# Slot lists of a top-2 mixture of experts: one-hots per choice of a token in place of per expert

## Chip, cores and metric

The kernel runs on 1 core of one Trainium2 chip. The metric is the device time of one execution in microseconds (us); the profile adds the span that the hardware profiler saw.

## The reference

The kernel computes one decoder layer on `x` of 8 x 256 tokens of width 256: a Mamba block, a cross attention, and a block made of a causal attention and a mixture of experts. Only the last part matters here, cut to its core:

```python
def _moe(x, gate, w1, w2, w3):                  # 2048 tokens, 4 experts, TOP_K = 2, HIDDEN = 768
    xf = x.reshape(-1, D)
    probs = softmax(xf @ gate)
    w, idx = top_k(probs, 2)
    w = w / sum(w, axis=-1)
    comb = einsum('nk,nke->ne', w, one_hot(idx, 4))
    for e in range(4):
        h = silu(xf @ w1[e]) * (xf @ w3[e])
        out = out + comb[:, e:e + 1] * (h @ w2[e])
```

Every token goes to exactly two experts, with a weight for each.

## The kernel before

Four groups of 512 tokens pass through three stages each (Mamba, cross attention, attention). At the end of the third, a group's rows are stored to `out` (the residual) and, normed, to `normed_rows` in DRAM. The fourth group's stage also sends for the experts' weights. After that comes `stage_experts`, the last stage, which the diff touches.

**The lists.** A token is a partition p and a tile t of `NT` = 16 (token = 128 t + p). The experts' work is cut into `SLOTS` = 35 slots of 128 tokens; a slot belongs to one expert, and `SW` = 36 is that number made even. For each token and expert VectorE works out a rank (`rank`: how many experts are better), `sel` (rank under 1.5), the weights `comb`, and from TensorE's counts a position in the expert's queue; its low 7 bits are a row (`rowf`), the rest plus the expert's `begin` the slot (`slotf`, 0 for a position outside the expert's slots). Tokens that did not choose the expert get positions behind those that did (`off`), so they fill its last slot with weight 0. Then lines 1983 to 1994 run once per expert: `in_slot`, a one-hot over 36 slots for 16 tiles (576 elements), `in_row`, a one-hot over 128 rows (2048 elements), and three products `marks` of `in_slot` with the token's number, the high part and the low part of its weight (576 elements each). TensorE adds `in_row` transposed times `marks` over 16 tiles and 4 experts (line 1806, 64 matmuls of 108 columns) in one bank, `LIST`: row by slot, the token's number and its weight in two parts. `in_row` and `marks` have two buffers, hence the wait for `lists_ready` from the third expert on. VectorE then copies the weights to `ws` and the numbers, with those for slots past the last, to `ids` (lines 2002 to 2005), and raises `slots_ready`.

**The slots.** GpSimd waits for `slots_ready` (line 1777), gathers the first three slots' rows by `ids` (line 1774), makes low parts of weights (line 1768) between later gathers, and adds each slot's result to `out` by a scatter (line 1790). TensorE turns a slot's rows (line 1815), multiplies with the up weights in split precision (three matmuls per product, lines 98 to 100), turns the hidden rows (line 1842) and multiplies with the down weights. ScalarE makes the high parts of the weights (line 1890) ahead of all this, rounds `comb` among them (line 1893), and then serves the slots with `x_high`, the tanh and the hidden rows. VectorE's own low parts of weights (line 1926) stand behind `slots_ready` in its order, followed by its part of each slot.

**Order.** Each engine's order is written out by hand; there is no planner. `Chain` gives VectorE waits on itself: `then` only counts, `sync` waits for all counted, `link` is both.

Of the kernel before, what the change touches and what calls it, by code (L numbers as in the profile page):

```python
# [6 lines left out]
F32 = mybir.dt.float32  # L7
I32 = mybir.dt.int32
FR = mybir.dt.float32r
ALU = mybir.AluOpType  # L10
ACT = mybir.ActivationFunctionType
AX_X = mybir.AxisListType.X

P = 128
# [27 lines left out]
NE, HID = 4, 3 * D  # L42
# [12 lines left out]
NT = TOK // P  # L55
SLOTS = 2 * NT + NE - 1
SW = SLOTS + SLOTS % 2
# [1637 lines left out]
def stage_experts(nc, ctx, I, K, W, RAW, normed_rows, out, at_stage, ps, s, stored):  # L1695

    with ExitStack() as own:
        def sb(name, shape, dt=F32):
            return own.enter_context(nc.sbuf_tensor("e_" + name, shape, dt))
# [7 lines left out]
        iota, tok, left = (tables[:, c - C_N:c - C_N + n] for c, n in ((C_IOTA, P), (C_TOK, NT), (C_LEFT, NT)))  # L1707
        lg = K["logits"]
        ex, rank, tmp, sel, comb, cum, pos, off = (sb(n, [P, NT, NE]) for n in "ex rank tmp sel comb cum pos off".split())
# [5 lines left out]
        rowf, slotf = sb("rowf", [P, NT, NE]), sb("slotf", [P, NT, NE])  # L1715
        tiles_i, tiles, begin = sb("tiles_i", [P, NE], I32), sb("tiles", [P, NE]), sb("begin", [P, NE + 1])
        ch_, cl_ = sb("comb_high", [P, NT, NE], FR), sb("comb_low", [P, NT, NE], FR)
        idf, ws, past = sb("idf", [P, SW]), sb("ws", [P, SW]), sb("past", [P, SW])
        ids, which = sb("ids", [P, SW], I32), sb("which", [P, SW], I32)
# [3 lines left out]
        with ExitStack() as lists:  # L1723
            in_row, in_slot, marks = (lists.enter_context(nc.sbuf_tensor("e_" + n, shape, dt)) for n, shape, dt in
                                      (("in_row", [P, 2, NT, P], FR), ("in_slot", [P, NT, SW], F32),
                                       ("marks", [P, 2, NT, 3 * SW], FR)))
        xh, xl = sb("xh", [P, 2, KD, P], FR), sb("xl", [P, 2, KD, P], FR)
# [7 lines left out]
        LG, SUMS, LIST = ps[7], ps[6], ps[5]  # L1735
# [58 lines left out]
        def _(pe):  # L1794
# [3 lines left out]
            chosen = sel[:].rearrange("p t e -> p (t e)")  # L1798
# [4 lines left out]
            for e in range(NE):  # L1803
                pe.wait_ge(s["positions_ready"], e + 1)
                for t in range(NT):
                    ins = pe.matmul(LIST[:, 0:3 * SW], in_row[:, e % 2, t], marks[:, e % 2, t], start=e == t == 0,
                                    stop=e == NE - 1 and t == NT - 1)
                ins.then_inc(s["lists_ready"], 1)
# [72 lines left out]
        def _(act):  # L1881
# [7 lines left out]
            for i in range(len(PIECES)):  # L1889
                act.activation(piece(wh, i), piece(RAW, i), ACT.Copy).then_inc(s["weights_high"], 1)  # L1890
                if i == 5:
                    act.wait_ge(s["chosen"], 2)
                    act.activation(ch_[:], comb[:], ACT.Copy).then_inc(s["weights_rounded"], 1)
# [26 lines left out]
        def _(dve):  # L1920
            ch = Chain(dve, s["chain"])
# [7 lines left out]
            for r in run:  # L1929
# [19 lines left out]
                                     op0=ALU.mult, op1=ALU.mult).then_inc(s["chosen"], 1)  # L1949
            dve.wait_ge(s["tables_in"], 16)  # L1950
# [22 lines left out]
            ch.then(dve.tensor_copy(slotf[:], slot_i[:]))  # L1973
            for e in range(NE):
                ch.link(dve.tensor_tensor(begin[:, e + 1:e + 2], begin[:, e:e + 1], tiles[:, e:e + 1], ALU.add))
# [3 lines left out]
            shape = [P, NT, SW]  # L1979
            numbers = iota[:, 1:SW + 1]  # L1980
            dve.wait_ge(s["weights_rounded"], 1)
            ch.link(dve.tensor_tensor(cl_[:], comb[:], ch_[:].bitcast(F32), ALU.subtract))
            for e in range(NE):
                if e >= 2:
                    dve.wait_ge(s["lists_ready"], e - 1)
                ch.then(dve.tensor_tensor(in_slot[:], numbers.unsqueeze(1).to_broadcast(shape),
                                          slotf[:, :, e].unsqueeze(2).to_broadcast(shape), ALU.is_equal))
                ch.link(dve.tensor_tensor(in_row[:, e % 2], iota.unsqueeze(1).to_broadcast([P, NT, P]),  # L1988
                                          rowf[:, :, e].unsqueeze(2).to_broadcast([P, NT, P]), ALU.is_equal))
                for i, v in enumerate((tok, ch_[:, :, e].bitcast(F32), cl_[:, :, e].bitcast(F32))):  # L1990
                    ch.then(dve.tensor_tensor(marks[:, e % 2, :, i * SW:(i + 1) * SW], in_slot[:],  # L1991
                                              v.unsqueeze(2).to_broadcast(shape), ALU.mult))
                ch.sync()
                dve.sem_inc(s["positions_ready"], 1)
# [5 lines left out]
            ch.then(dve.tensor_scalar(past[:], numbers, begin[:, NE:NE + 1], tok[:, 0:1], ALU.is_ge, ALU.mult))  # L2000
            dve.wait_ge(s["lists_ready"], NE)
# [3 lines left out]
            ch.link(dve.tensor_copy(ids[:], idf[:]))  # L2005
# [71 lines left out]
         "positions_ready lists_ready slots_ready weights_high weights_low_by_pool weights_low_by_vector "  # L2077
# [112 lines left out]
```

## Time and profile before

| | |
|---|---|
| median of 3 runs | 1335.28 us (1331.49 to 1336.55) |
| the profiled execution | 1328.2 us |
| its span | 1326.4 us |
| PE (TensorE) busy | 1145.7 us, 86% |
| DVE (VectorE) busy | 886.0 us, 67% |
| ACT (ScalarE) busy | 696.0 us, 52% |
| POOL (GpSimd) busy | 376.5 us, 28% |
| mean granted clock of PE | 0.943 |

How to read it: the busy shares are means over stages with different limits, and the stage of the experts, from about 1009 us on, is a small part with a limit of its own. So the rows further on are of that stage: the chain of waits says what the end hangs on, the timeline of an engine gives single instructions, and the stretches give busy times and the granted clock (1.00 is 2.4 GHz, 0.50 is 1.2 GHz).

### The profile page before, as it was taken

Reading aid. Unit: us, or ns where it says so; the run is one execution under the profiler, and the core shown is the slowest. Engines: PE = TensorE matmul, PEld = TensorE weight load, DVE = VectorE, ACT = ScalarE, POOL = GpSimd, SP = SyncE. Lnnn points to the kernel's source line nnn. Section 1 sums busy time; section 2 is a strip of 40 time slices with the busy share of each in tenths; the row PEclk is TensorE's granted clock in tenths of the full one; section 3 lists DMA queues with packets and bytes.
Section 4 is the critical chain, followed back from the end, with each engine's and each line's share of the span. In section 5 each row is a group of like instructions: output and inputs, shape, how many; then the busy total and the mean of one; then the engine's idle time right before and its main releaser. Section 6 shows DMA issues by size and latency. Waiting matters only on the chain. (4 is left out here: it accounts for less than half of the span.)

```text
span 1326.4 us, 24036 instructions
## 1 busy us (share of the span) xinstructions
PE 1145.7 (86%) x7686; PEld 930.1 (70%) x7686; DVE 886.0 (67%) x2743; ACT 696.0 (52%) x1803; POOL 376.5 (28%) x453
## 2 busy tenths in 40 slices
PE   5888988889899888889987889898874689999997
PEld 3676776657677666677776657677763568888886
DVE  5776857767585687676756767675687865555554
ACT  4737828653585484547728563683675123323322
POOL 2305512040143201214421040242200383333332
PEclk9898998989999898999999989899897599999999
DMA  7016500010562001026400010661701012212221
GB/s 261 1 41 149 130 18 1 1 64 1 120 152 49 17 2 64 1 62 148 109 17 1 8 57 3 149 142 43 285 2 35 12 22 40 41 33 41 36 38 24
DMA packets 45768, 80.29 MB, mean 61 GB/s; under 512 B 8560, under 2 KB 18288, under 8 KB 45136
## 3 DMA queue, kind: packets, MB, share of 16 engines
q1 hardware_dynamic: 37488, 69.19, 19.4%
q0 software_dynamic: 6720, 9.18, 4.2%
q8 instruction: 66, 1.08, 0.3%
q10 hardware_dynamic: 1440, 0.39, 0.1%
q14 instruction: 54, 0.44, 0.1%
HBM read 28.01 MB, written 8.78 MB: 28 GB/s over the span
## 5 line engine op out<-in xcount | busy, mean ns | idle before, releaser
L869 POOL TENSOR_TENSOR b_pp<-b_pp,b_rc 128x512 f32<-128x512 f32 x128 | 133.0, 1042 | 248.1 <-DVE b_rc L1090 248.1
L1051 ACT ACTIVATE b_pp<-b_pp,b_nm 128x256 f32<-128x256 f32 x256 | 127.9, 501 | 37.5 <-DVE b_nm L1084 36.4
L1084 DVE CUSTOM_DVE_ANT_0 b_pp<-bank,mask 128x256 f32<-128x256 f32 x256 | 97.9, 421 | 60.3 <-PE bank L915 59.4
L1602 DVE CUSTOM_DVE_ANT_0 c_pp<-bank,const 128x128 f32<-128x128 f32 (+1 forms) x256 | 79.7, 354 | 49.9 <-PE bank L1356 48.8
L1904 ACT ACTIVATE e_th<-bank 128x512 f32<-128x512 f32 x35 | 21.0, 601 | 153.8 <-PE bank L100 153.8
L1790 POOL DMA_INDIRECT out<-e_ys,e_ids x35 | 56.4, 1612 | 144.9 <-DVE e_ys L2033 144.8
L98 PE MATMUL bank<-e_up_low,e_xh 128*128 x210 | 90.1, 429 | 7.7 <-DVE e_xl L206 6.1
L913 PE MATMUL bank<-k_low_twice,b_qst 128*128 128x256 f32 x256 | 74.0, 312 | 14.7 <-DMA b_qst<-b_ql 13.1
L1365 PE MATMUL bank<-const,c_pp 128*128 128x128 f32 x384 | 68.6, 292 | 18.7 <-ACT c_pp L1523 11.8
L100 PE MATMUL bank<-e_up_high,e_xh 128*128 x210 | 84.3, 401 | 0.0
L99 PE MATMUL bank<-e_up_high,e_xl 128*128 x210 | 83.7, 399 | 0.0
L927 PE MATMUL bank<-const,b_pp 128*128 128x128 f32 x512 | 78.3, 276 | 2.7 <-POOL b_pp L869 2.7
L195 PE MATMUL bank<-identr 128*128 128x512 f32 x184 | 54.9, 450 | 28.9 <-PEq L775 16.1
L2016 DVE SCALAR_TENSOR_TENSOR e_th<-e_th,bank 128x512 f32<-128x512 f32 x70 | 38.7, 554 | 59.5 <-ACT e_th L1904 52.4
L913 PEld LDWEIGHTS bank<-k_low_twice,b_qst 128*128 128x128 f32 x256 | 49.8, 194 | 36.6 <-issue 16.2
L939 PE MATMUL bank<-b_pt,b_va 128*64 128x256 f32 x512 | 69.4, 392 | 1.5 <-issue 1.5
L1293 POOL TENSOR_TENSOR c_heads<-c_prod,c_heads 128x256 fp32r<-128x256 f32 x16 | 11.7, 733 | 203.7 <-ACT c_heads L1505 203.7
L915 PE MATMUL bank<-b_kst,b_qst 128*128 128x256 f32 x256 | 67.5, 286 | 0.0
L651 DVE SCALAR_TENSOR_TENSOR a_cv<-bank,taps,a_cv 128x510 f32<-128x510 f32 (+2 forms) x72 | 53.5, 746 | 20.7 <-ACT a_cv L582 19.0
L195 PEld LDWEIGHTS bank<-identr 128*128 128x128 f32 x184 | 38.4, 217 | 39.2 <-issue 16.8
L1523 ACT ACTIVATE c_pp<-c_pp,c_nm 128x256 f32<-128x256 f32 x128 | 64.9, 507 | 0.0
L1365 PEld LDWEIGHTS bank<-const,c_pp 128*128 128x128 f32 x384 | 44.8, 147 | 28.2 <-ACT c_pp L1523 22.0
(415 smaller groups left out, 3615.7 us busy)
## 6 DMA issues: line engine op xcount, KB each, us to landing
b_kst<-b_kh SPq DMA_DIRECT2D x128, 128.0 KB, 2.3
k_low_twice<-b_kl SPq DMA_DIRECT2D x128, 128.0 KB, 2.3
b_qst<-b_ql SPq DMA_DIRECT2D x64, 128.0 KB, 2.4
raw_up<-in_w SPq DMA_DIRECT2D x4, 768.0 KB, 10.1
raw_down<-in_w SPq DMA_DIRECT2D x4, 768.0 KB, 11.9
XN<-in_x SPq DMA_DIRECT2D x5, 512.0 KB, 3.2
context<-in_ctxT SPq DMA_DIRECT2D x4, 512.0 KB, 5.6
mask<-in_mask SPq DMA_DIRECT2D x4, 512.0 KB, 6.4
```

Of the source, the lines that this page charges most:

```text
L98: pe.matmul(out, ah, bl, start=start, stop=False)
L99: pe.matmul(out, al, bh, start=False, stop=False)
L100: return pe.matmul(out, ah, bh, start=False, stop=stop)
L195: pe.matmul(bank[:].rearrange("p (a b) -> p a b", b=P), K["identr"][:], K["identr"][:].unsqueeze(1).to_broadcast([P, GN // P, P]), start=T ...
L869: pool.tensor_tensor(pp[:, n % PB], pp[:, n % PB], rc[:, n % PB].unsqueeze(2).to_broadcast([P, QT, S]), ALU.mult).then_inc(s["probs_normal ...
L913: pe.matmul(out, qst[:, j % 2, hp, tokens(b, qt)], klst[j % 2][:, hp, b * S:(b + 1) * S], start=True, stop=False)
L927: ins = pe.transpose(T2[n % 2][:, kt * S + qt * P:kt * S + (qt + 1) * P], pp[:, n % PB, qt, kt * P:(kt + 1) * P], ident)
L939: ins = pe.matmul(O2[u % 2][rows, 0:S], va[:, b * QT + kt, 2 * j + hp, :], pt[:, hp, kt * S:(kt + 1) * S], start=kt == 0, stop=kt == QT - 1)
L1051: act.activation(pp[:, n % PB, qt, :], pp[:, n % PB, qt, :], ACT.Exp, bias=nm[:, n % PB, qt:qt + 1], scale=-1.0, accum_out=sums[:, n % PB, ...
L1084: dve.tensor_tensor_reduce(out=pp[:, n % PB, qt, :], in0=S2[n % 2][:, qt * S:(qt + 1) * S], in1=mask[:, b * QT + qt, :], scale=-1.0, scala ...
L1365: ins = pe.transpose(TB[n % 2][:, i * P:(i + 1) * P], pp[:, n % PB, i * P:(i + 1) * P], ident)
L1602: dve.tensor_tensor_reduce(out=pp[:, n % PB, w], in0=SB[n % 3][:, w], in1=causal[:, (QT - 1 - qt) * P:QT * P], scale=-AD ** -0.5, scalar=3 ...
```

## The change

The lists are made per choice (first or second expert of the token) and no longer per expert. VectorE makes `choice`, a one-hot of the rank for ranks 0 and 1, and picks from `comb`, `rowf` and `slotf` the values of the chosen expert (`picked`, a product and a sum over 4 experts each). ScalarE rounds the picked weights, and waits for `picked` in place of the second `chosen`. For each choice, in two halves of 8 tiles, VectorE makes the same five tensors as before over the half's tiles; each choice has its own buffer, so that the waits for `lists_ready` go. TensorE adds 8 matmuls per half.

Fillers no longer come from all tokens. For an expert with a single slot (`single`), the tokens of the last two tiles that did not choose it fill it, by `pad_slot`, `pad_row` and `pad_marks` over 2 tiles and 4 experts and 8 matmuls of 36 columns. Elsewhere a filler takes the token of the same row in the slot ahead: token numbers are listed plus one (`tok1`), 0 means empty, and three operations on `fill` put the neighbour's number there and take the one away again.

```diff
@@ TensorE
-            for e in range(NE):
-                pe.wait_ge(s["positions_ready"], e + 1)
-                for t in range(NT):
-                    ins = pe.matmul(LIST[:, 0:3 * SW], in_row[:, e % 2, t], marks[:, e % 2, t], start=e == t == 0,
-                                    stop=e == NE - 1 and t == NT - 1)
-                ins.then_inc(s["lists_ready"], 1)
+            for c in range(2):
+                for half in range(2):
+                    pe.wait_ge(s["positions_ready"], 2 * c + half + 1)
+                    for t in range(half * NT // 2, (half + 1) * NT // 2):
+                        pe.matmul(LIST[:, 0:3 * SW], in_row[:, c, t], marks[:, c, t], start=c == t == 0, stop=False)
+            pe.wait_ge(s["positions_ready"], 5)
+            for t in range(2):
+                for e in range(NE):
+                    ins = pe.matmul(LIST[:, 0:SW], pad_row[:, t, e], pad_marks[:, t, e], start=False, stop=t == 1 and e == NE - 1)
+            ins.then_inc(s["lists_ready"], 1)
@@ ScalarE
-                    act.wait_ge(s["chosen"], 2)
-                    act.activation(ch_[:], comb[:], ACT.Copy).then_inc(s["weights_rounded"], 1)
+                    act.wait_ge(s["picked"], 1)
+                    act.activation(ch_[:], picked[:, 0], ACT.Copy).then_inc(s["weights_rounded"], 1)
@@ VectorE, behind comb
+            for c in range(2):
+                ch.then(dve.tensor_scalar(choice[:, :, c], rank[:], float(c), None, ALU.is_equal))
+            ch.sync()
+            dve.wait_ge(s["chosen"], 2)
+            ch.link(dve.tensor_tensor(pick[:], choice[:], comb[:].unsqueeze(2).to_broadcast([P, NT, 2, NE]), ALU.mult))
+            dve.tensor_reduce(picked[:, 0], pick[:], AX_X, ALU.add).then_inc(s["picked"], 1)
...
+            ch.then(dve.tensor_scalar(tok1[:], tok, 1.0, None, ALU.add))
+            ch.then(dve.tensor_scalar(single[:], tiles[:], 1.5, None, ALU.is_lt))
...
+            ch.link(dve.tensor_tensor(pads[:], slotf[:, NT - 2:NT], single[:].unsqueeze(1).to_broadcast([P, 2, NE]), ALU.mult))
+            ch.then(dve.scalar_tensor_tensor(out=pads[:], in0=rank[:, NT - 2:NT], scalar=1.5, in1=pads[:], op0=ALU.is_gt, op1=ALU.mult))
+            for i, x in ((1, rowf), (2, slotf)):
+                ch.link(dve.tensor_tensor(pick[:], choice[:], x[:].unsqueeze(2).to_broadcast([P, NT, 2, NE]), ALU.mult))
+                ch.link(dve.tensor_reduce(picked[:, i], pick[:], AX_X, ALU.add))
             dve.wait_ge(s["weights_rounded"], 1)
...
-            for e in range(NE):
-                if e >= 2:
-                    dve.wait_ge(s["lists_ready"], e - 1)
-                ch.then(dve.tensor_tensor(in_slot[:], numbers.unsqueeze(1).to_broadcast(shape),
-                                          slotf[:, :, e].unsqueeze(2).to_broadcast(shape), ALU.is_equal))
-                ch.link(dve.tensor_tensor(in_row[:, e % 2], iota.unsqueeze(1).to_broadcast([P, NT, P]),
-                                          rowf[:, :, e].unsqueeze(2).to_broadcast([P, NT, P]), ALU.is_equal))
-                for i, v in enumerate((tok, ch_[:, :, e].bitcast(F32), cl_[:, :, e].bitcast(F32))):
-                    ch.then(dve.tensor_tensor(marks[:, e % 2, :, i * SW:(i + 1) * SW], in_slot[:],
-                                              v.unsqueeze(2).to_broadcast(shape), ALU.mult))
-                ch.sync()
-                dve.sem_inc(s["positions_ready"], 1)
+            for c in range(2):
+                for half in range(2):
+                    some = slice(half * NT // 2, (half + 1) * NT // 2)
+                    shape = [P, NT // 2, SW]
+                    ch.then(dve.tensor_tensor(in_slot[:, some], numbers.unsqueeze(1).to_broadcast(shape),
+                                              picked[:, 2, some, c].unsqueeze(2).to_broadcast(shape), ALU.is_equal))
+                    ch.link(dve.tensor_tensor(in_row[:, c, some], iota.unsqueeze(1).to_broadcast([P, NT // 2, P]),
+                                              picked[:, 1, some, c].unsqueeze(2).to_broadcast([P, NT // 2, P]), ALU.is_equal))
+                    for i, v in enumerate((tok1[:, some], ch_[:, some, c].bitcast(F32), cl_[:, some, c].bitcast(F32))):
+                        ch.then(dve.tensor_tensor(marks[:, c, some, i * SW:(i + 1) * SW], in_slot[:, some],
+                                                  v.unsqueeze(2).to_broadcast(shape), ALU.mult))
+                    ch.sync()
+                    dve.sem_inc(s["positions_ready"], 1)
+            shape = [P, 2, NE, SW]
+            ch.link(dve.tensor_tensor(pad_slot[:], numbers.unsqueeze(1).unsqueeze(1).to_broadcast(shape),
+                                      pads[:].unsqueeze(3).to_broadcast(shape), ALU.is_equal))
+            ch.then(dve.tensor_tensor(pad_row[:], iota.unsqueeze(1).unsqueeze(1).to_broadcast([P, 2, NE, P]),
+                                      rowf[:, NT - 2:NT].unsqueeze(3).to_broadcast([P, 2, NE, P]), ALU.is_equal))
+            ch.then(dve.tensor_tensor(pad_marks[:], pad_slot[:], tok1[:, NT - 2:NT].unsqueeze(2).unsqueeze(3).to_broadcast(shape), ALU.mult))
+            ch.sync()
+            dve.sem_inc(s["positions_ready"], 1)
...
-            dve.wait_ge(s["lists_ready"], NE)
+            dve.wait_ge(s["lists_ready"], 1)
...
-            ch.link(dve.tensor_copy(ids[:], idf[:]))
+            ch.then(dve.tensor_scalar(fill[:, 0:1], idf[:, 0:1], -1.0, None, ALU.add))
+            ch.link(dve.scalar_tensor_tensor(out=fill[:, 1:SW], in0=idf[:, 1:SW], scalar=0.0, in1=idf[:, 0:SW - 1],
+                                             op0=ALU.is_equal, op1=ALU.mult))
+            ch.link(dve.scalar_tensor_tensor(out=fill[:, 1:SW], in0=fill[:, 1:SW], scalar=-1.0, in1=idf[:, 1:SW],
+                                             op0=ALU.add, op1=ALU.add))
+            ch.link(dve.tensor_copy(ids[:], fill[:]))
```

## Rows read from the trace of the kernel before

**Rows 1.** Chain of waits, last stage: start us, us, what, count

```profile
1041.32 2.10 DVE e_marks L1991 x3
1043.53 3.68 PE bank L1806 x16
...
1048.32 4.43 DMA e_xg<-normed_rows,e_ids
...
1054.86 7.32 DVE e_down_low L1926
```

**Rows 2.** Timeline of ACT: start us, us, what, count, idle before and its releaser

```profile
1029.02 1.47 ACT L1890 ACTIVATE e_down_high<-raw_down 128x1536 fp32r<-128x1536 f32 x1
```

**Rows 3.** Timeline of POOL, its first instruction in this stage

```profile
1048.32 2.61 POOL L1774 DMA_INDIRECT e_xg<-normed_rows,e_ids  x1 [49.50 <-DVEq L2006]
```

**Rows 4.** Stretches: length, busy by engine, granted clock, DMA share, GB/s

```profile
1038.33:1043.57 5.24, 3.66 (x17) 3.49 (x17) 5.05 (x6) 0.00 (x0) 0.00 (x0) 0.50 0.00 0
...
1055.00:1058.20 3.20, 3.20 (x8) 2.53 (x9) 3.20 (x1) 0.24 (x1) 3.20 (x2) 0.50 0.00 0
1058.20:1061.24 3.04, 3.04 (x14) 2.15 (x12) 3.04 (x1) 1.26 (x4) 2.88 (x2) 0.95 0.00 0
...
1063.50:1065.90 2.40, 0.00 (x1) 0.01 (x1) 2.37 (x7) 0.00 (x0) 2.40 (x1) 0.88 0.19 55
1065.90:1068.50 2.60, 2.60 (x6) 2.03 (x7) 2.60 (x2) 0.00 (x0) 2.60 (x2) 0.50 0.02 6
...
1098.70:1105.90 7.20, 7.20 (x46) 6.30 (x45) 4.07 (x9) 2.27 (x6) 2.56 (x2) 1.00 0.23 39
```

**Rows 5.** Timeline of DVE ahead of the lists

```profile
1015.67 0.20 DVE L1944 TENSOR_SCALAR e_sel<-e_rank 128x64 f32<-128x64 f32 x1
...
1016.57 0.23 DVE L1948 SCALAR_TENSOR_TENSOR e_comb<-e_tmp,e_sm 128x64 f32<-128x64 f32 x1
1016.90 0.23 DVE L1953 TENSOR_TENSOR e_off<-e_sel,e_tables 128x64 f32<-128x64 f32 x1
...
1017.50 0.23 DVE L1957 COPY e_run<-bank 128x64 f32<-128x64 f32 x1
...
1020.51 0.74 DVE L1975 TENSOR_TENSOR e_begin<-e_begin,e_tiles 128x1 f32<-128x1 f32 x4
...
1022.35 0.23 DVE L1982 TENSOR_TENSOR e_comb_low<-e_comb,e_comb_high 128x64 fp32r<-128x64 f32 x1 [0.45 <-ACT e_comb_high L1893]
```

**Rows 6.** Timeline of DVE, the first of four experts' lists

```profile
1022.61 0.76 DVE L1986 TENSOR_TENSOR e_in_slot<-e_tables,e_slotf 128x576 f32<-128x576 f32 x1
1023.29 2.29 DVE L1988 TENSOR_TENSOR e_in_row<-e_tables,e_rowf 128x2048 fp32r<-128x2048 f32 x1
1025.61 0.76 DVE L1991 TENSOR_TENSOR e_marks<-e_in_slot,e_tables 128x576 fp32r<-128x576 f32 x1
...
1026.95 0.75 DVE L1991 TENSOR_TENSOR e_marks<-e_in_slot,e_comb_low 128x576 fp32r<-128x576 f32 x1
1027.85 0.76 DVE L1986 TENSOR_TENSOR e_in_slot<-e_tables,e_slotf 128x576 f32<-128x576 f32 x1
```

**Rows 7.** Timeline of DVE behind the lists

```profile
1043.57 0.24 DVE L1995 TENSOR_SCALAR e_whichf<-e_tables,e_begin 128x36 f32<-128x36 f32 x1
...
1047.23 0.20 DVE L2002 COPY e_ws<-bank 128x36 f32<-128x36 f32 x1 [2.41 <-PE bank L1806]
1047.46 0.19 DVE L2003 TENSOR_TENSOR e_ws<-e_ws,bank 128x36 f32<-128x36 f32 x1
1047.57 0.18 DVE L2004 TENSOR_TENSOR e_idf<-e_past,bank 128x36 f32<-128x36 f32 x1
1047.79 0.18 DVE L2005 CAST e_ids<-e_idf 128x36 int32<-128x36 f32 x1
```

**Rows 8.** Timeline of PE, two of the gate's matmuls of 4 columns

```profile
1011.66 0.35 PE L98 MATMUL bank<-gate_low,c_parts 128*128 128x4 f32 x1
1011.88 0.35 PE L99 MATMUL bank<-gate_high,c_parts 128*128 128x4 f32 x1
```

More of the change, by code:

```diff
@@ L1716, in stage_experts @@
         tiles_i, tiles, begin = sb("tiles_i", [P, NE], I32), sb("tiles", [P, NE]), sb("begin", [P, NE + 1])
-        ch_, cl_ = sb("comb_high", [P, NT, NE], FR), sb("comb_low", [P, NT, NE], FR)
+        choice, pick, picked = sb("choice", [P, NT, 2, NE]), sb("pick", [P, NT, 2, NE]), sb("picked", [P, 3, NT, 2])
+        ch_, cl_ = sb("comb_high", [P, NT, 2], FR), sb("comb_low", [P, NT, 2], FR)
         idf, ws, past = sb("idf", [P, SW]), sb("ws", [P, SW]), sb("past", [P, SW])
+        fill, tok1, single, pads = sb("fill", [P, SW]), sb("tok1", [P, NT]), sb("single", [P, NE]), sb("pads", [P, 2, NE])
         ids, which = sb("ids", [P, SW], I32), sb("which", [P, SW], I32)
@@ L1726, in stage_experts @@
                                        ("marks", [P, 2, NT, 3 * SW], FR)))
+            pad_row, pad_slot, pad_marks = (lists.enter_context(nc.sbuf_tensor("e_" + n, shape, dt)) for n, shape, dt in
+                                            (("pad_row", [P, 2, NE, P], FR), ("pad_slot", [P, 2, NE, SW], F32),
+                                             ("pad_marks", [P, 2, NE, SW], FR)))
         xh, xl = sb("xh", [P, 2, KD, P], FR), sb("xl", [P, 2, KD, P], FR)
@@ L1978, in _ @@
             ch.link(dve.tensor_tensor(slotf[:], slotf[:], tmp[:], ALU.mult))
-            shape = [P, NT, SW]
             numbers = iota[:, 1:SW + 1]
-            dve.wait_ge(s["weights_rounded"], 1)
-            ch.link(dve.tensor_tensor(cl_[:], comb[:], ch_[:].bitcast(F32), ALU.subtract))
-            for e in range(NE):
-                if e >= 2:
-                    dve.wait_ge(s["lists_ready"], e - 1)
-                ch.then(dve.tensor_tensor(in_slot[:], numbers.unsqueeze(1).to_broadcast(shape),
-                                          slotf[:, :, e].unsqueeze(2).to_broadcast(shape), ALU.is_equal))
-                ch.link(dve.tensor_tensor(in_row[:, e % 2], iota.unsqueeze(1).to_broadcast([P, NT, P]),
-                                          rowf[:, :, e].unsqueeze(2).to_broadcast([P, NT, P]), ALU.is_equal))
-                for i, v in enumerate((tok, ch_[:, :, e].bitcast(F32), cl_[:, :, e].bitcast(F32))):
-                    ch.then(dve.tensor_tensor(marks[:, e % 2, :, i * SW:(i + 1) * SW], in_slot[:],
-                                              v.unsqueeze(2).to_broadcast(shape), ALU.mult))
-                ch.sync()
-                dve.sem_inc(s["positions_ready"], 1)
@@ new lines, in _ @@
+            dve.wait_ge(s["weights_rounded"], 1)
+            ch.link(dve.tensor_tensor(cl_[:], picked[:, 0], ch_[:].bitcast(F32), ALU.subtract))
+            for c in range(2):
[11 more added lines that the diff above has]
+                    dve.sem_inc(s["positions_ready"], 1)
@@ L1999, in _ @@
             ch.then(dve.tensor_copy(which[:], whichf[:]))
-            ch.then(dve.tensor_scalar(past[:], numbers, begin[:, NE:NE + 1], tok[:, 0:1], ALU.is_ge, ALU.mult))
-            dve.wait_ge(s["lists_ready"], NE)
+            ch.then(dve.tensor_scalar(past[:], numbers, begin[:, NE:NE + 1], tok1[:, 0:1], ALU.is_ge, ALU.mult))
+            dve.wait_ge(s["lists_ready"], 1)
             ch.link(dve.tensor_copy(ws[:], LIST[:, SW:2 * SW]))
@@ L2076 @@
 SEM_E = ("tables_in logits_ready logits_copied logits_shifted gate_exp chain chosen counted weights_rounded "
-         "positions_ready lists_ready slots_ready weights_high weights_low_by_pool weights_low_by_vector "
+         "picked positions_ready lists_ready slots_ready weights_high weights_low_by_pool weights_low_by_vector "
          "gathered_0 gathered_1 gathered_2 x_turned x_high x_low up_first up_last up_mid first_tanh last_tanh "
```

## The prediction

> **What bounds the kernel now.** I read the chain of waits first, around the last stage, because the diff touches nothing else. It runs on VectorE through the building of the four experts' lists (the last three products of expert 3 at 1041.32), then on TensorE through that expert's 16 list matmuls, then through the gather of the first slot's rows, and then through VectorE's low part of a down weight [rows 1]. So each microsecond by which the token numbers `ids` are ready earlier should pull the rest ahead. Three things could void that: other work that the first slots need and that doesn't move, a cover that ends later, and TensorE's clock. Other work: ScalarE's last high part of a weight starts at 1029.02 and takes 1.47, so all are done at 1030.5, 17 us before `ids` [rows 2]; GpSimd sat 49.5 us until VectorE's release of `slots_ready` (line 2006), and its gathers, its low parts and all scatters stand behind that wait in its order [rows 3]; VectorE's low parts stand behind it too. SP has only the wait for the end. All of them move with it. Behind this stage TensorE is busy 7.20 of 7.20 us in a slot's length [rows 4], so nothing absorbs an earlier start. The profiled execution took 1328.2 us, of which 1326.4 are its span and 1.8 lie around it; the median shown, 1335.28, is 7.1 above it. I take the difference worked out on the trace from the median.
>
> **Prices per instruction.** On VectorE a two-tensor operation on 64, 576 and 2048 elements takes 0.23, 0.76 and 2.29 us [rows 5, 6]. They lie on one line: 1.04 ns an element and 0.16 fixed. Hence 128 elements cost 0.29, 288 cost 0.46 and 1024 cost 1.22. One that nothing waits for lets the next start some 0.08 before its end (1022.61 to 1023.29 for 0.76); a `link` adds 0.03 behind the end (1023.29 to 1025.61 for 2.29); the end of a group with its `sync` and `sem_inc` takes 0.90 for 0.75 [rows 6]. Small ones go at 0.11 unlinked (1047.46 to 1047.57) and 0.22 linked (1047.57 to 1047.79) [rows 7].
>
> **Ahead of the lists, added.** (a) Behind `comb`: two compares (2 x 0.11, then a `sync`), the product of 128 elements (linked, 0.33) and its reduction (unlinked, 0.20). `comb` starts at 1016.57, so they put `off` at 1017.58 for 1016.90, +0.68. The copy of the counts at 1017.50 stood 0.2 behind what VectorE alone needed (0.26 + 0.14 behind 1016.90), waiting for TensorE's counts; that wait goes, and +0.48 is left. (b) `tok1` and `single`, ahead of the four `begin` sums at 1020.51: +0.17. (c) Behind the last `slotf`: two small operations on 8 elements (0.19 + 0.08), and twice a product and a reduction of 128 elements, all linked (4 x 0.325): +1.57. VectorE was free for `cl_` at 1021.9 and sat 0.45 for ScalarE's rounding until 1022.35 [rows 5]. That wait was a cover: the additions of 2.22 put `cl_` at 1024.16, ScalarE's rounding ended at 1022.25 and isn't moved (it now waits for `picked`, which is there at 1017.7), and 0.41 of the 2.22 is hidden. The first list operation starts at 1024.39 for 1022.61: **+1.78**.
>
> **The lists.** Before, one expert takes 5.24 (1022.61 to 1027.85), four 20.96, up to 1043.57 [rows 6, 7]. After, a half of a choice has 8 tiles: 0.38 + 1.25 + 0.37 + 0.37 + 0.61 = 2.98, four of them 11.92. The pads add 0.49 + 1.14 + 0.61 = 2.24. Together 14.16: **-6.80**. With +1.78, VectorE is through at 1038.55 for 1043.57, -5.02. Bounds: if sixteen short runs of 36 or 128 in a half cost as their row for sixteen does, this is exact to 0.1; were the four-deep patterns of the pads twice as dear, it would be 2.2 less. No row shows such a pattern, but the products of 16 x 36 and 16 x 128 keep to the line, so I take the line.
>
> **Behind the lists.** TensorE's 16 list matmuls of the last expert start at 1043.53 and VectorE reads them at 1047.23: 3.70, of which 16 x 0.213 are steps and 0.29 the end. VectorE sat 2.41 of it [rows 1, 7]. Now 8 pad matmuls of 36 columns are left. The gate's matmuls of 4 columns step at 0.21 too at this clock (1011.66 to 1011.88) [rows 8], as do those of 108, so 36 columns lie between two equal rows: 8 x 0.213 + 0.29, less 0.05 for the shorter last one, 1.95. The 8 matmuls of each half take 1.7 to 1.9 and fit under the next 2.98 (and under the pads' 2.24). The five operations for `which` and `past` take 1.24 from 1038.55 and end before 1040.5, so TensorE stays last: `ws` at **1040.5 for 1047.23, -6.78**. The tail adds three operations for `fill`: 0.08 + 0.22 + 0.22: **+0.52**. Sum: **-6.26 us at `slots_ready`**. The removed waits for `lists_ready` cost nothing before, since 3.66 of matmuls lay under 5.24 of VectorE.
>
> **A rule against the change.** The sum above has 18 more instructions than before, all on VectorE. The row shows that an unlinked one overlaps its follower by 0.08 [rows 6]. The Trainium skill (VectorE: DVE Perf Modes, section "The DRAIN you can't avoid") has it that the next operation doesn't start until the pipe is empty, and advises fewer operations. By it the 8 unlinked additions would cost their whole durations, 8 x 0.08, an estimate of 0.6 more, so a gain of 5.6 and 1329.7, inside the second rival below. The trace doesn't agree with it here, and the sum goes by the rows.
>
> **After `slots_ready`.** The gather's issue (2.61, its first [rows 3]), its landing, the transposes and the low parts follow in the same order at the same distances. VectorE and GpSimd hinder each other in the first slots (7.32 for the down piece on the chain [rows 1]), but both move together. The slots hold the same tokens in the same rows. Fillers repeat other rows in gathers and scatters of the same size. 35 slots stay. I take nothing for this: 0, with -1 to +1 as bounds.
> So: 1328.2 - 6.3 = 1321.9 for such an execution, and 1335.28 - 6.3 = **1329.0** for the median.
>
> **Rivals.**
> *The clock helps.* The granted clock was 0.50 from the first list matmul to past 1055; it rose in the stretch behind 1058.2, and fell again close to 1065.9 (0.88 in the stretch before it) [rows 4]. It did not rise in bursts of 3.66 followed by 1.6 of idleness. The new half and the pads make a stretch of 4.1 with a gap of 0.4 in it; at half the step of 0.213 the 8 pad matmuls would save 0.8. And if the shift of 6.3 us keeps the clock up past 1065.9, six matmuls come at half the step, 1.3 less. The Trainium skill (TensorE: Matmul & The Clock Gate, "What's actually happening") says that sustained activity releases the throttle; the rise behind 1058.2 agrees. Against: the 36 columns are light work, and 5 us of idleness follow. Time: 1335.28 - 6.3 - 1.3 = 1327.7.
> *Small operations cost more.* The strided picks, the products over runs of 4 and the pads run off the line: 18 instructions by 0.1 more each, 1.8, hence 1330.8. The 64-element rows with broadcasts lie on the line, which speaks against it.
> *Something unmoved takes over.* The first slots wait for weights: 1335. For it only speaks that low parts are late in the first slots; but they stand behind `slots_ready`.
> *The clock hurts (slower than before).* TensorE comes to the first slot at another phase and stays at 1.2 GHz for more slots than the one that did in part. A slot of 7.20 takes up to 7.20 more. It decides from the point where one whole slot more is slow (7.2 against 6.3); with two it is 1335.28 - 6.3 + 14.4 = 1343.4. Against: the second rise came soon behind the 2.60 of its burst's slow start, and a slot further on has no idle time in which the clock could fall [rows 4].
>
> **Chances.** Forecast as worked out 0.55, the clock helps 0.20, small operations cost more 0.17, unmoved work 0.05, the clock hurts 0.03. A measurement of this kernel tells about 0.5%, 6.7 us, from no change; the bound is 1328.6, only 0.4 below my forecast. Of the forecast's 0.55 I give 0.22 to its lower side, of the helping clock 0.19, of the others 0.01: faster 0.42. Slower 0.03, the rest 0.55. The three times shown spread over 5 us, so a median wanders by 2. The range goes from 1324.5 (both gains of the clock, 2.1, and the wandering) to 1333.0 (small operations, and the wandering).
>
> **What would show it.** On VectorE's timeline: `off` 0.7 later; `cl_` without idle time ahead of it, near 1024; in_row of 1024 elements at 1.22 four times, the same for the pads; a half every 2.98. On TensorE 32 list matmuls in four batches and 8 pad matmuls. The copy of `ws` some 1.95 behind the release of the pads, and `slots_ready` 6.3 before its old place. From there to the end the distance must be the old 278 us. It is wrong if the halves take over 3.3, if the last wait is VectorE's and not TensorE's, or if the distance behind `slots_ready` changes by over 2 us.

## The result: faster by 0.8%, and more than the lists give

The changed kernel takes 1322.17 us (median of 5, 1319.3 to 1327.26) against 1332.19 for the kernel before in the same measurement. The ratio is 0.9923, with a 95% interval of 0.9902 to 0.9944: 10 us less, where 6.3 were forecast. The time lies 2.3 us under the range that was given, so the forecast had the direction and missed the size. It subtracted from 1335.28, the median of three executions of the kernel before; the median of five is 3.1 lower, and that is a part of the distance to the forecast's 1329.0. Two later timings of the changed kernel, unchanged, gave 0.9894 [0.9875, 0.9914] and 0.9911 [0.9890, 0.9933].

The page of the changed kernel (busy us, share of the span, count):

```profile
span 1325.4 us, 24008 instructions
...
PE 1146.5 (86%) x7662; PEld 931.9 (70%) x7662; DVE 882.4 (67%) x2761; ACT 696.5 (53%) x1803; POOL 377.1 (28%) x453
```

This execution took 1327.26 us, the slowest of its five. Its span is only 1.0 below that of the kernel before, so whoever compares the two pages finds no gain. The stages ahead of the experts have the same code in both kernels and differ from one execution to the next: `e_mx`, the first operation behind the gate's logits, starts at 1021.97 here and started at 1012.70 before; in ten other profiled executions of kernels with the lists of before and the same earlier stages it starts anywhere from 1013.77 to 1018.94. So the readings below go by stretches that begin and end inside the last stage, not by spans. Where the first of them begins (VectorE), before and after:

```profile
1012.70 0.22 DVE L1933 TENSOR_REDUCE e_mx<-logits 128x16 f32<-128x64 f32 x1 [3.66 <-ACT logits L1883]
```

```profile
1021.97 0.22 DVE L1942 TENSOR_REDUCE e_mx<-logits 128x16 f32<-128x64 f32 x1 [5.33 <-ACT logits L1892]
```

VectorE's timeline of the changed kernel, from the additions ahead of the lists to the second half:

```profile
1026.64 0.29 DVE L1964 TENSOR_REDUCE e_picked<-e_pick 128x32 f32<-128x128 f32 x1
1026.85 0.21 DVE L1968 TENSOR_TENSOR e_off<-e_sel,e_tables 128x64 f32<-128x64 f32 x1
...
1033.06 0.29 DVE L2001 TENSOR_REDUCE e_picked<-e_pick 128x32 f32<-128x128 f32 x1
1033.38 0.19 DVE L2003 TENSOR_TENSOR e_comb_low<-e_picked,e_comb_high 128x32 fp32r<-128x32 f32 x1
1033.61 0.46 DVE L2008 TENSOR_TENSOR e_in_slot<-e_tables,e_picked 128x288 f32<-128x288 f32 x1
1033.99 1.22 DVE L2010 TENSOR_TENSOR e_in_row<-e_tables,e_picked 128x1024 fp32r<-128x1024 f32 x1
1035.24 0.46 DVE L2013 TENSOR_TENSOR e_marks<-e_in_slot,e_tok 128x288 fp32r<-128x288 f32 x1
...
1036.58 0.46 DVE L2008 TENSOR_TENSOR e_in_slot<-e_tables,e_picked 128x288 f32<-128x288 f32 x1
```

These answer [rows 5, 6]: 0.29 for 128 elements, 0.46 for 288, 1.22 for 1024, a half every 2.97, and no idle time ahead of `e_comb_low`. The pads and the end of the lists (VectorE), with TensorE's two last batches:

```profile
1045.49 0.46 DVE L2018 TENSOR_TENSOR e_pad_slot<-e_tables,e_pads 128x288 f32<-128x288 f32 x1
1045.99 1.23 DVE L2020 TENSOR_TENSOR e_pad_row<-e_tables,e_rowf 128x1024 fp32r<-128x1024 f32 x1
1047.13 0.45 DVE L2022 TENSOR_TENSOR e_pad_marks<-e_pad_slot,e_tok 128x288 fp32r<-128x288 f32 x1
1047.73 0.24 DVE L2025 TENSOR_SCALAR e_whichf<-e_tables,e_begin 128x36 f32<-128x36 f32 x1
...
1049.62 0.20 DVE L2032 COPY e_ws<-bank 128x36 f32<-128x36 f32 x1 [0.65 <-PE bank L1816]
...
1050.70 0.18 DVE L2040 CAST e_ids<-e_fill 128x36 int32<-128x36 f32 x1
```

```profile
1045.46 1.96 PE L1812 MATMUL bank<-e_marks,e_in_row 128*128 128x108 f32 x8 [1.02 <-DVEq L2016]
1047.69 1.90 PE L1816 MATMUL bank<-e_pad_marks,e_pad_row 128*128 128x36 f32 x8 [0.28 <-DVEq L2024]
```

For [rows 7] it came as forecast: VectorE waits 0.65 in place of 2.41, still for TensorE, and the copy of `ws` comes 1.93 behind the start of the pad matmuls (forecast 1.95).

Where the stretch ends (GpSimd), after:

```profile
1051.24 2.61 POOL L1779 DMA_INDIRECT e_xg<-normed_rows,e_ids  x1 [44.81 <-DVEq L2041]
```

GpSimd's first gather is issued at 1051.24, so 29.27 behind `e_mx`; before it was 35.62, from 1012.70 to 1048.32 [rows 3]. That is 6.35 less for 6.26 forecast.

What was not forecast is further on. The starts of ScalarE's first tanh of three slots in a row, before and after:

```profile
1192.91 0.60 ACT L1904 ACTIVATE e_th<-bank 128x512 f32<-128x512 f32 x1 [4.24 <-PE bank L100]
1200.10 0.60 ACT L1904 ACTIVATE e_th<-bank 128x512 f32<-128x512 f32 x1 [4.24 <-PE bank L100]
1207.28 0.60 ACT L1904 ACTIVATE e_th<-bank 128x512 f32<-128x512 f32 x1 [4.24 <-PE bank L100]
```

```profile
1194.16 0.60 ACT L1913 ACTIVATE e_th<-bank 128x512 f32<-128x512 f32 x1 [4.11 <-PE bank L100]
1201.22 0.60 ACT L1913 ACTIVATE e_th<-bank 128x512 f32<-128x512 f32 x1 [4.11 <-PE bank L100]
1208.28 0.60 ACT L1913 ACTIVATE e_th<-bank 128x512 f32<-128x512 f32 x1 [4.11 <-PE bank L100]
```

A slot takes 7.06 us in place of 7.19, though not an instruction in it was touched. From the fourth slot's tanh to the 35th's there are 31 slots: 222.81 before, 218.87 after, 3.9 us. It is TensorE that steps faster (a group of TensorE between 1100 and 1300 us, busy us, mean ns of one), before and after:

```profile
L99 PE MATMUL bank<-e_down_high,e_hl 128*128 x168 | 47.3, 282 | 0.0
```

```profile
L99 PE MATMUL bank<-e_down_high,e_hl 128*128 x171 | 47.2, 276 | 0.0
```

A slot's 18 down matmuls, from their first start to the next instruction's, take 2.12 us before and 2.04 after, the first six up matmuls 1.41 and 1.37; the other two groups of six up matmuls stay at 1.46 to 1.48. The granted clock was 1.00 in both.

### The profile page after: what moved, and what is told of

Its sections match the earlier page's. It is cut to its first block and busy times, and to the rows that moved or that the text cites. A ratio compares the mean times of both kernels' runs of the same rounds, so it can differ in the third digit from the quotient of the medians.

```text
span 1325.4 us, 24008 instructions
## 1 busy us (share of the span) xinstructions
PE 1146.5 (86%) x7662; PEld 931.9 (70%) x7662; DVE 882.4 (67%) x2761; ACT 696.5 (53%) x1803; POOL 377.1 (28%) x453
## 3 DMA queue, kind: packets, MB, share of 16 engines
q8 instruction: 66, 1.08, 0.3%
q10 hardware_dynamic: 1440, 0.39, 0.2%
## 5 line engine op out<-in xcount | busy, mean ns | idle before, releaser
L195 PE MATMUL bank<-identr 128*128 128x512 f32 x184 | 58.1, 470 | 28.9 <-PEq L775 16.1
```

The source lines that it names most:

```text
L195: pe.matmul(bank[:].rearrange("p (a b) -> p a b", b=P), K["identr"][:], K["identr"][:].unsqueeze(1).to_broadcast([P, GN // P, P]), start=T ...
```

## The experiments

**The question.** Two theories for the shorter slot. *Placement*: the change lays seven new small tiles ahead of `xg` and makes two smaller, 1440 bytes per partition in all, so `xg`, `xh`, `xl`, `th`, `p3`, `hh`, `hl` and `ys` start elsewhere in SBUF (`hh` at 196352 and not 194912), and TensorE's reads depend on that. *Execution*: the slot's length differs by itself, or comes with the fillers' order or the clock's phase.

The table has what the profiled executions gave: the stretch from `e_mx` to the first gather (column "lists"), a slot's length (the mean over 31), and the down matmuls' block, all in us; the last column is the measured ratio to the kernel before with its interval, where it was timed.

| kernel | lists | slot | down block | ratio |
|---|---|---|---|---|
| before | 35.62 | 7.19 | 2.12 | |
| changed | 29.27 | 7.06 | 2.04 | 0.9923 [0.9902, 0.9944] |
| e1 before, 32 bytes ahead of xg | 35.73 | 7.17 | 2.04, 2.12, 2.11 in turn | 1.0001 [0.9988, 1.0014] |
| e2 changed, 32 bytes ahead of xg | 29.25 | 7.17 | 2.10 | 0.9934 [0.9919, 0.9949] |
| e3 before, 32 bytes ahead of hh | 35.21 | 7.17 | 2.12 | 1.0005 [0.9993, 1.0017] |
| e4 before, 64 bytes ahead of xg | 35.21 | 7.22 | 2.13 | 1.0009 [0.9995, 1.0023] |
| e5 changed, xg and all behind it at the addresses of before | 29.26 | 7.19 | 2.12 | 0.9950 [0.9934, 0.9965] |
| e6 before, xg and all behind it at the changed addresses | 35.56 | 7.06 | 2.04 | 0.9964 [0.9951, 0.9978] |
| e7 changed again | 29.27 | 7.06 | 2.04 | 0.9894 [0.9875, 0.9914] |
| e8 before again | 35.23 | 7.19 | 2.12 | 0.9995 [0.9981, 1.0009] |
| e9 before, 1440 bytes ahead of xh | 35.65 | 7.16 | 2.13 | |
| e10 before, xg alone moved | 35.20 | 7.19 | 2.12 | |
| e11 before, 1440 bytes ahead of hh | 35.21 | 7.11 | 2.04 | |
| e12 changed, all tiles on 64 bytes | 29.23 | 7.17 | 2.05, 2.12, 2.12 in turn | 0.9961 [0.9945, 0.9978] |
| e13 before without later gathers | 36.16 | 7.19 | 2.12 | |
| e14 before without scatters | 35.22 | 7.19 | 2.12 | |
| e15, e16 changed, whole choices | 29.04, 29.03 | 7.06 | 2.04 | 0.9917 [0.9895, 0.9940] |
| e17 changed again | 29.26 | 7.06 | 2.04 | 0.9911 [0.9890, 0.9933] |

**First guess: multiples of 64.** The old `hh` starts 32 bytes past a multiple of 64, the new one on it. Four kernels moved the tiles by 32 or 64 bytes. The edit of e1, e2 and e4 (there with 16 words):

```diff
+        gap = sb("gap", [P, 8])
         xg = sb("xg", [P, 3, D])
```

> The kernel before, with 32 unused bytes per partition laid ahead of xg, and nothing else changed: xg, the lists, xh, xl, th, p3, hh, hl and ys start 32 bytes later. In the kernel before they start 32 bytes past a multiple of 64 in SBUF; the new tiles of the change (1440 bytes) put them on a multiple of 64. Theory of placement: the step of the down matmuls falls from 0.118 to 0.113 us, a slot's length from 7.19 to 7.06 us, and the time by 34 x 0.127 = 4.3 us against the kernel before; slots_ready stays where it was. Rival (the shorter slot comes with the new order of the fillers, with the shifted phase of the clock, or from execution to execution): the slot's length stays 7.19 and the time is unchanged within 1 us.

> The changed kernel with 32 unused bytes per partition ahead of xg, so that the slots' tiles start 32 bytes past a multiple of 64 again, as before the change. Theory of placement: a slot takes 7.19 us again and the time is 4.3 us above the changed kernel, so 6 us below the kernel before (the forecast's 6.3, the lists alone). Rival: a slot takes 7.06 as in the changed kernel, and the time is some 10 us below the kernel before.

e3 has the gap ahead of `hh`:

> The kernel before with the 32 unused bytes ahead of hh only: hh, hl and ys start on a multiple of 64, while xg, xh, xl, th and p3 stay 32 bytes past one. Theory A (the step of a down matmul hangs on its stationary operand, hh or hl): the down matmuls step at 0.113, and a slot takes about 7.08 or a little less (18 x 0.0045 = 0.08 of the 0.127 gained; the rest belongs to the up matmuls with xh and xl). Theory B (it hangs on the tiles that VectorE and ScalarE write and read beside it, th and p3 among them): the step stays 0.118 and the slot at 7.19.

> The kernel before with 64 unused bytes ahead of xg: every address of the slots' tiles moves, but they still start 32 bytes past a multiple of 64. Theory of the multiple of 64: nothing changes, a slot takes 7.19. Rival (any other place in memory, a matter of 128 bytes or of distance between tiles): the slot's length changes.

The guess fell. e1 puts the slots' tiles on multiples of 64 and gains nothing that can be measured: 7.17 a slot, since only every third down block is short. Nor does e3 gain: it puts `hh` on a multiple of 64, and the blocks stay at 2.12. In e2 the slot grew to 7.17, not quite back to 7.19, and the time stayed 8.8 us below that of the kernel before (0.9934), where 6 were expected. By the stretches it should be 6.3 for the lists and 32 x 0.02 for the slots, 7.0; the interval, 6.8 to 10.8, holds that and not 6. Moving by 64 was not neutral either (7.22). So addresses count, but not by that rule. The rival of the execution stood open.

**Addresses exchanged.** e5 lays the new tiles into the lists' memory, which `xh` and the rest reuse, and makes up with a gap for the two tiles that became smaller; e6 only adds room:

```diff
-        choice, pick, picked = sb("choice", [P, NT, 2, NE]), ...
-        fill, tok1, single, pads = sb("fill", [P, SW]), ...
+        gap = sb("gap", [P, 64])
         xg = sb("xg", [P, 3, D])
         with ExitStack() as lists:
...
+            choice, pick, picked, fill, tok1, single, pads = (lists.enter_context(nc.sbuf_tensor(...
```

```diff
+        gap = sb("gap", [P, 360])
         xg = sb("xg", [P, 3, D])
```

> The changed kernel with its new small tiles laid into the memory of the lists, so that xg, the lists, xh, xl, th, p3, hh, hl and ys have exactly the addresses that they have in the kernel before. All instructions are those of the changed kernel. Theory of placement (the addresses, by whatever rule, set the length of a slot): a slot takes 7.19 us, and the time is 6.3 us below the kernel before. Theory of the execution (the slot's length differs from one execution or load to the next and the addresses don't matter): a slot takes any of the lengths seen (7.06 to 7.22), and the time lies where the changed kernel's lies, 8 to 10 us below the kernel before.

> The kernel before with 1440 unused bytes per partition ahead of xg, so that xg and all later tiles have exactly the addresses that they have in the changed kernel. Theory of placement: a slot takes 7.06 us and the time is 4 us below the kernel before. Theory of the execution: the time is that of the kernel before within 1 us, whatever the slot's length in the profiled one.

> The changed kernel once more, unchanged: a second profiled execution. Theory of placement: a slot takes 7.06 us again. Theory of the execution: it takes another length, between 7.06 and 7.22. Either way the stretch from e_mx to the first gather takes 29.3 us again.

> The kernel before once more, unchanged: a second profiled execution. Theory of placement: a slot takes 7.19 us again. Theory of the execution: another length. The stretch from e_mx to the first gather takes 35.6 us, or up to 0.5 less where the clock differs at the gate's matmuls.

This settles it. With the old addresses the changed kernel has the old slot, with the new ones the old kernel has the new slot, and each kernel repeats its own (7.19 twice, 7.06 twice). The same three starts and the same group, in e6, whose program is that of the kernel before:

```profile
1190.20 0.60 ACT L1905 ACTIVATE e_th<-bank 128x512 f32<-128x512 f32 x1 [4.11 <-PE bank L100]
1197.26 0.60 ACT L1905 ACTIVATE e_th<-bank 128x512 f32<-128x512 f32 x1 [4.11 <-PE bank L100]
1204.32 0.60 ACT L1905 ACTIVATE e_th<-bank 128x512 f32<-128x512 f32 x1 [4.11 <-PE bank L100]
```

```profile
L99 PE MATMUL bank<-e_down_high,e_hl 128*128 x170 | 46.9, 276 | 0.0
```

And e5, whose program is that of the changed kernel:

```profile
1190.01 0.60 ACT L1915 ACTIVATE e_th<-bank 128x512 f32<-128x512 f32 x1 [4.24 <-PE bank L100]
1197.20 0.60 ACT L1915 ACTIVATE e_th<-bank 128x512 f32<-128x512 f32 x1 [4.24 <-PE bank L100]
```

```profile
L99 PE MATMUL bank<-e_down_high,e_hl 128*128 x168 | 47.3, 282 | 0.0
```

The times follow: the lists alone (e5) give 1 - 0.9950 = 0.50%, 6.7 us (4.7 to 8.8); the addresses alone (e6) give 0.36%, 4.8 us (2.9 to 6.5). Worked out from the stretches it is 6.3 and 32 x 0.127 = 4.1, together 10.4 of 1332, a ratio of 0.9922, inside the intervals of the first and the last timing of the changed kernel. The timing of e7, on four executions, is lower still (0.9894, interval up to 0.9914), and no stretch that was read accounts for it: its profiled execution has the same stretches, and its `e_mx` at 1013.75, early among the 1012.7 to 1022.0 seen.

**Which tile.** e9 has the 1440 bytes ahead of `xh`, e11 ahead of `hh`; e10 moves `xg` alone.

```diff
-        xg = sb("xg", [P, 3, D])
+        gap = sb("gap", [P, 3 * D])
...
         ys = sb("ys", [P, 2, D])
+        room = sb("room", [P, 360])
+        xg = sb("xg", [P, 3, D])
```

> The kernel before with the 1440 unused bytes ahead of xh, behind xg: xh, xl, th, p3, hh, hl and ys have the addresses of the changed kernel, xg keeps its own of the kernel before. Theory X (a slot's length hangs on where the gathers of the next slots write, xg, beside TensorE's reads; for it speaks that with 32 bytes every third down block took 2.04 us, and xg has three buffers): a slot stays at 7.19 and the down blocks at 2.12. Theory H (it hangs on the operands of the matmuls or on th and p3): 7.06 and 2.04.

> The kernel before with xg moved to the end of memory, on a multiple of 64 and a whole number of KB from its place in the changed kernel; an unused tile of its size stands in its old place, so that all others keep their addresses of the kernel before. Theory X: a slot takes 7.06 and the down blocks 2.04. Theory H: 7.19 and 2.12.

> The kernel before with the 1440 unused bytes ahead of hh only: hh, hl and ys at the changed kernel's addresses, xg, xh, xl, th and p3 at those of the kernel before. Within theory H: if hh and hl alone count, the down blocks take 2.04; if th, p3, xh or xl count, 2.12. Theory X: 2.12 and 7.19.

The same group in e11 and in e9:

```profile
L99 PE MATMUL bank<-e_down_high,e_hl 128*128 x168 | 46.4, 276 | 0.0
```

```profile
L99 PE MATMUL bank<-e_down_high,e_hl 128*128 x168 | 47.0, 280 | 0.0
```

Moving `hh`, `hl` and `ys` alone is enough for the short down block (2.04), and leaves the first up matmuls at 1.41. But in e9 `hh` and `hl` stand at those same addresses, `xh`, `xl`, `th` and `p3` are moved too, `xg` isn't, and the down block is 2.13; the up matmuls are at 1.38 there. So neither theory of this round holds alone: the address of `hh` doesn't decide by itself, and `xg` alone does nothing. Yet e9 and e6 differ, in what the slots use, in the place of `xg` only, and there the down block is 2.13 and 2.04: it hangs on several tiles together. Nor is the first up block a matter of `xh` and `xl` alone: in e3, where only `hh`, `hl` and `ys` move, by 32 bytes, it takes 1.39 for 1.41, about as much as e3's slot is shorter by. By what rule the tiles act together stays open.

**Everything on a multiple of 64**, in all stages, as a try at a better version (a helper lays 32 unused bytes ahead of each tile that needs them):

```diff
+            if -(-nc.sbuf_base // 32) % 2:
+                st.enter_context(nc.sbuf_tensor(name + "_gap", [P, 8], F32))
+            yield st.enter_context(nc.sbuf_tensor(name, shape, dt))
```

> The changed kernel with every tile of all stages started on a multiple of 64 bytes (32 unused bytes ahead of each that would not). xg, xh, xl, hh and hl stay on a multiple of 64 here. If reads or writes that start 32 bytes past a multiple of 64 cost time wherever they are, the stages ahead of the experts gain too and the time falls below the changed kernel's by several us, 1310 to 1318. If the gain belongs to the experts' slots alone, or to a meeting of particular tiles, the time is the changed kernel's, 1318 to 1324, or loses the gain again with a slot of 7.1 to 7.2.

The second case of the expectation: the slot is 7.17 and the time 0.9961, slower than the changed kernel as it is. An orderly layout is no cure.

**What the reads meet.** e13 leaves out the gathers behind the third (and works on the first three slots' rows throughout), e14 the scatters but the last; the waits that counted them go too.

```diff
             for n in range(SLOTS):
-                if n + 3 < SLOTS:
-                    gather(n + 3)
```

```diff
+                if n < SLOTS - 1:
+                    continue
                 pool.wait_ge(s["rows_scaled"], n + 1)
```

> The kernel before, which gathers the rows of the first three slots only and works on these in all later slots (the gathers of slots 3 to 34 are left out). Theory G (the gathers' writes into xg meet TensorE's reads of hh and of the down weights, and cost the step): down blocks fall to 2.04 from slot 3 on, and a slot to 7.1. Theory O (the other engines' reads and writes of xh, th, p3 and hh are what it meets): they stay at 2.12 and 7.19.

> The kernel before without the scatters of slots 0 to 33 (only the last slot's result is added to the output; the others' are left out). If the scatters' reads of ys are what costs the down blocks, they take 2.04 and a slot 7.1; if not, 2.12 and 7.19 from slot 4 on (the first slots get earlier, as GpSimd's low parts no longer wait behind scatters).

Neither: the slot is 7.19 in both. The group in e13:

```profile
L99 PE MATMUL bank<-e_down_high,e_hl 128*128 x168 | 47.3, 282 | 0.0
```

So neither the gathers nor the scatters, each left out by itself, are what the down matmuls meet at the old addresses. The Trainium skill (SBUF — State Buffer, section "Terms") has it that DMA and engine accesses use separate ports and cannot conflict; these two runs agree. What is left, by elimination and not shown, are the reads and writes of the engines themselves, TensorE's two operands among them; that was not taken apart. In e1 and e12 the block lengths repeat every third slot, as the three buffers of `xg` do, which TensorE transposes in each slot; why is open too.

**The halves.** e15 and e16 make each choice in one piece:

```diff
-                for half in range(2):
-                    some = slice(half * NT // 2, (half + 1) * NT // 2)
-                    shape = [P, NT // 2, SW]
+                for half in range(1):
+                    some = slice(0, NT)
+                    shape = [P, NT, SW]
```

> The changed kernel with each choice in one piece of 16 tiles in place of two halves; same work, no idle waits added. By the rows VectorE saves four starts of a group (2 x 5.24 = 10.5 for 4 x 2.98 = 11.9), but TensorE's 16 matmuls of the second choice (3.4) reach past the pads' 2.24, and the 8 pad matmuls (1.7) queue behind them: ws 10.5 + 3.4 + 1.7 + 0.25 = 15.9 behind the first list operation, for 16.0 now. So the stretch from e_mx to the first gather stays at 29.3 within 0.3, with the last wait at 2.1 in place of 0.65. Rival (the halves are what makes the change): the stretch grows by 1.5 or more. A slot stays at 7.06.

> The changed kernel with whole choices, timed. The stretch up to the first gather was 0.2 us shorter than with halves, and a slot 7.06 as there: the time is the changed kernel's within 1 us, 0.2 below it if anything. If its single time of 1318.84 is a gain of its own (TensorE's longer burst of 16 matmuls raising the clock before the first slot), it lies 1.5 or more below the changed kernel timed beside it.

> The changed kernel, unchanged, timed beside the version with whole choices. If 6.3 us (lists) and 4.1 (32 slots by 0.127, placement) are all there is, the ratio to the kernel before is 1 - 10.4/1332 = 0.9922, and a slot takes 7.06 again.

TensorE's timeline of e15:

```profile
1037.65 3.66 PE L1811 MATMUL bank<-e_marks,e_in_row 128*128 128x108 f32 x16 [1.58 <-DVEq L2015]
1041.11 1.85 PE L1815 MATMUL bank<-e_pad_marks,e_pad_row 128*128 128x36 f32 x8
```

The 8 pad matmuls stand right behind the 16 and wait for nothing. The last wait is 1.82 for 0.65 (2.1 was expected), VectorE's part 1.4 shorter, and the whole 0.23 us shorter than with halves (0.1 was worked out). So the halves carry none of the gain: the per-choice lists do. Timed side by side the two can't be told apart (1320.74 and 1321.32 us, ratios 0.9917 and 0.9911 with intervals some 0.4% wide).

## Why the prediction missed

Its working for the lists held, term by term, in the changed kernel's own trace (stretches from `e_mx`, so that the execution's early stages drop out):

- Ahead of the lists, +1.78: the first list operation stands 11.64 behind `e_mx` (1033.61) for 9.91 before, +1.73. The two covers came as written: the wait for TensorE's counts is gone, the wait for ScalarE's rounding too.
- The lists and pads, 14.16: 14.12 (1033.61 to 1047.73). The four-deep patterns of the pads cost their elements and no more.
- Behind the lists, `ws` 1.95 behind the pads' release: 1.93. The tail, +0.52: `ws` to `ids` takes 1.08 for 0.56.
- Together -6.35 for -6.26. A part of this agreement is luck, for the old stretch is not a fixed number. Of the eleven profiled executions of the old lists, six took 35.20 to 35.23, four 35.56 to 35.73 and one (e13) 36.16; the changed kernels take 29.0 to 29.3. What differs is VectorE's wait for ScalarE's rounding: 0.45 us in the execution that the prediction read, 1.00 in e13, none in e8 (35.23). ScalarE starts its high parts late in the first two, by 0.29 and 0.83, and by the profile it waits there for the store of `normed_rows`. Against an execution without that wait the lists give 6.0 and not 6.3: the cover of 0.41 that the prediction counted on stood in this execution, not in every one.
- The rule set against the change (the Trainium skill, VectorE: DVE Perf Modes, section "The DRAIN you can't avoid") would have cost 0.6. The same section goes on that a next operation that is not held starts earlier. So the trace agrees with the section as a whole, though the prediction said it did not: `in_row` starts at 1033.99, 0.08 before `in_slot` (1033.61 + 0.46) ends.

The step that failed is "After `slots_ready`", which goes from "The slots hold the same tokens in the same rows" to "I take nothing for this: 0, with -1 to +1 as bounds". It counted instructions, order and waits and did not look at where the new tiles push the old ones. The term is -4.1 (32 slots by 0.127), not 0, and so outside its own bounds of -1 to +1. That it is a gain was luck: 32 bytes more would have left a slot of 7.17 (e2), and 64 bytes more than before made it 7.22 (e4). The check that the prediction itself named for it caught it: "From there to the end the distance must be the old 278 us" was 274.2 from the first gather's issue on, for 278.1 before (1326.4 - 1048.32).

The rest of the distance to 1329.0 is the base: the 3.1 us between 1335.28 and 1332.19. Either alone would have stayed in the range (1335.28 - 10.4 = 1324.9, and 1332.19 - 6.3 = 1325.9, above its lower end of 1324.5); it took both to fall out of it.

Neither of the clock's rivals is shown as an effect of the change. The step of the pad matmuls stayed at that of 1.2 GHz. The stretch from the first to the fourth tanh, in which the clock falls and rises, took 27.3 to 27.4 in three executions of the changed kernel and 27.1 and 28.4 in two of the kernel before; with whole choices it took 25.7 once and 28.7 once. So it goes both ways from one execution to the next, by more than the 1.3 us that the first rival asked for. Small operations cost what the line through the rows says. No unmoved work took over: 9.57 us lie between the first gather and the first tanh for 9.64.

The bound between "same" and "faster" was 0.4 us from the forecast, less than the 2 us that the prediction allowed a median to wander, so its 0.42 for faster was close to an even chance. The lists alone (e5) measured 0.9950, on that bound; the missed term decided it.

## What to carry to other kernels

New tiles move all tiles that are allocated behind them, and a loop that TensorE bounds can gain or lose some 2% of its length by that alone, as the slot did here (7.06 to 7.22). Whoever sizes an edit by its instructions should print the addresses of both versions, and when a stretch changes whose instructions did not, exchange the addresses first: old program at the new addresses, new program at the old. A gain found so isn't owed to the idea that was tested. And where two spans are nearly equal, compare stretches that start and end inside the changed stage, for here the profiled executions hid a gain of 10 us.

## What the runs showed of the hardware that was not expected

- The step of the down matmuls (256 columns, each with its own weights) depends on where its operands and the slot's other tiles lie in SBUF: 2.04 or 2.12 us for 18 of them (113 or 118 ns each; 2.10 to 2.13 in other layouts), the first up block 1.37 to 1.42 for six. A slot took 7.06, 7.11, 7.16, 7.17, 7.19 or 7.22 us by layout alone, and each layout that was run twice repeated its length.
- It is no rule of 64 bytes: with `hh` on a multiple of 64 the down block took 2.04 (changed, e6, e11), 2.12 (e3) and 2.13 (e9), and with every tile of the kernel on one, two blocks in three took 2.12 (e12).
- A gather and a scatter of 128 KB each per slot run beside TensorE. At the old addresses neither cost its matmuls anything: without the gathers, and without the scatters, a slot took the same 7.19.
